# Cross-attention and feed-forward block on Trainium2: transfers in another order, the last group in halves, and the first normalisation on ScalarE from group 3 on

## Chip, cores and metric

One core of one Trainium2 chip. The metric is the device time of one execution in microseconds (us); the median over runs is compared. Engines are named TensorE (PE, its weight loads PEld), VectorE (DVE), ScalarE (ACT), GpSimd (POOL) and SyncE (SP); transfers are issued by an engine's queue, here nearly all by SP's.

## What is computed

64 sequences of 64 tokens, width 128, 16 heads of 8 features. Cut to what matters:

```python
x = x + xattn(layernorm(x), ctx, ctx, mask, key_mask)     # 16 heads, softmax over 64 keys
x = x + ffn(layernorm(x))                                 # 128 -> 512 -> 128
# xattn: Q = q Wq' + bq, K = ctx Wk' + bk, V = ctx Wv' + bv
#        softmax(where(m, -inf, Q K' / sqrt(8))) V
# ffn:   h = relu(x w1' + b1); q8(h) q8(w2)' + q16(b2), with q8 and q16 rounding to small floats
```

## The kernel before

The work is cut into 8 groups (`NG`) of 8 sequences, held as 4 tiles (`PAIRS`) of 128 tokens. A group has 8 chunks (`CH`), each half of the heads of one tile pair; there are 64 chunks (`NC`). Queries, keys and values are made in 32-bit floats and split into a 16-bit high part (ScalarE: `keys_high`, `queries_high`, `values_high`) and a low rest (DVE: `keys_low`, ...). SP's transfers put both into `k_stack` and `q_stack`, of which there are three each (`STACKS`), filled once with constants at the start (`fill_keys`, `fill_queries`, `fill_first_keys`, and two copies on GpSimd).

One chunk goes like this. `scores_for_max` (TensorE) makes scores whose row maximum DVE takes (`maxima`), about ten chunks ahead. When a group's eight are there, DVE negates them, TensorE transposes them, ScalarE writes `max_rows`, and SP puts these into `q_stack`. Then `scores` runs again with the maximum taken off, ScalarE makes `probs` and the high part `p_hi` (`exponentials`), GpSimd the rest `p_lo` (`low_probs`), TensorE multiplies by the values two chunks later (`weighted_values`), and DVE divides (`attention_out`). Four transfers (`regroup`) bring the heads of two tiles back into token order, DVE adds them (`add_attention`), and the second normalisation and the feed-forward part follow one to two groups later: `norm_stats`, `norm_variance`, GpSimd's `inverse_deviation`, `norm_apply`, `transpose_normed`, `ffn_up` four times (each followed by ScalarE's `hidden`), `ffn_down`, `ffn_out`, `add_ffn`, `store_y`. The first normalisation uses the same functions with n = 0; those with n = 1 belong to the second.

Every engine has its own program, written out by hand, in which it runs strictly in order: a loop over t (i = t // 8 is the group, n = t % 8 the chunk in it) with pieces of other groups hung on certain n. Semaphores tie the engines together. SP's loop runs over groups: keys of i + 2, regroup of the second half of i - 1, queries of i + 2, max rows of i + 1, first regroup of i, store of i - 2, loads of i + 5. An instruction that waits at the head of a queue holds back everything behind it. `keep_busy` puts products of no use on TensorE. DVE's `norm_apply` makes `(x - mean) * rstd` for four tiles, one instruction each. After chunk 63 the loops run on for two more rounds without scores (`LAST = NC + 2 * CH`), in which group 6's and group 7's feed-forward parts are done.

Line numbers that the rows name: L195 SP's transfers, L298 and L300 `inverse_deviation`, L317 GpSimd's fill, L325 `low_probs`, L454 and L461 statistics, L468 `norm_apply`, L474 low parts, L482 `maxima`, L504 `values_low`, L516 to L521 `attention_out`, L530 `add_attention`, L535 `add_ffn`, L661 `keys`, L673 `transpose_normed`, L704 `scores_for_max`, L731 `scores`, L750 `weighted_values`, L760 `ffn_up`, L772 `ffn_down`.

## Time and profile before

| | |
|---|---|
| median of 3 runs (lowest, highest) | 261.24 us (257.49, 262.52) |
| the profiled execution, its own time | 263.03 us |
| its span, first to last instruction | 261.1 us |
| mean granted clock of TensorE | 0.791 of full speed |
| busy: TensorE, its weight loads | 189.7 us (73%), 126.4 us (48%) |
| busy: DVE, ScalarE, GpSimd | 173.7 us (67%), 141.3 us (54%), 108.0 us (41%) |
| DMA read and written | 5.11 MB and 2.10 MB of HBM |

The rows of the profile come from one execution, whose times are counted from its first instruction. A row of a timeline gives start, length, engine and line, operation, what it writes and reads, its shape and how many instructions are merged, and in brackets how long the engine stood before it and what ended that.

### The profile page before, as it was taken

Reading aid. Unit: us, or ns where it says so; the run is one execution under the profiler, and the core shown is the slowest. Engines: PE = TensorE matmul, PEld = TensorE weight load, DVE = VectorE, ACT = ScalarE, POOL = GpSimd, SP = SyncE. Lnnn points to the kernel's source line nnn. Section 1 sums busy time; section 2 is a strip of 40 time slices with the busy share of each in tenths; the row PEclk is TensorE's granted clock in tenths of the full one; section 3 lists DMA queues with packets and bytes.
Section 4 is the critical chain, followed back from the end, with each engine's and each line's share of the span. In section 5 each row is a group of like instructions: output and inputs, shape, how many; then the busy total and the mean of one; then the engine's idle time right before and its main releaser. Section 6 shows DMA issues by size and latency. Waiting matters only on the chain.

```text
span 261.1 us, 7898 instructions
## 1 busy us (share of the span) xinstructions
PE 189.7 (73%) x3255; PEld 126.4 (48%) x3255; DVE 173.7 (67%) x447; ACT 141.3 (54%) x229; POOL 108.0 (41%) x108
## 2 busy tenths in 40 slices
PE   7732976369398489949957996699489759657392
PEld 2311552248367357735655675368366535532231
DVE  4879396597967967896758777795576773571401
ACT  4650172327468438745963786397458648803231
POOL 1796000516438514752545365254435535730100
PEclk9995577559869659977996899599759858958959
DMA  6440006302042131200430042113111011001011
GB/s 228 134 142 0 3 7 204 124 23 63 10 137 68 48 109 62 84 21 7 151 111 24 15 120 68 25 43 102 46 28 52 14 25 54 23 10 50 10 43 40
DMA packets 20683, 16.50 MB, mean 63 GB/s; under 512 B 10652, under 2 KB 17448, under 8 KB 20648
## 3 DMA queue, kind: packets, MB, share of 16 engines
q1 hardware_dynamic: 20264, 15.79, 19.9%
q8 instruction: 26, 0.43, 0.6%
q10 hardware_dynamic: 384, 0.21, 0.3%
q14 instruction: 9, 0.07, 0.1%
HBM read 5.11 MB, written 2.10 MB: 28 GB/s over the span
## 4 chain that ended last, share of the span: by engine, by line
DVE 29%; PE 22%; issue 18%; SPq 10%; POOL 9%; DMA 8%; ACT 2%; POOLq 1%; DVEq 0%
SPq L195 10%; DVE normed L468 7%; DVE row_max L482 6%; PE ps_c L760 5%; POOL p_lo L325 4%; PE ps_a L661 4%; DMA attn<-attn_q 4%; DMA q_stack<-q_lo 3%; PE ps_c L673 3%; DVE stats L454 3%; POOL k_stack L317 3%; DVE p_inv L519 2%; DVE x_all L530 2%; PE ps_s L704 2%; PE ps_s L731 2%
## 5 line engine op out<-in xcount | busy, mean ns | idle before, releaser
L325 POOL TENSOR_TENSOR p_lo<-probs,p_hi 128x512 f16<-128x512 f32 x64 | 74.4, 1165 | 104.4 <-ACT p_hi L396 104.4
L482 DVE TENSOR_REDUCE row_max<-ps_s 128x8 f32<-128x512 f32 x64 | 43.3, 683 | 15.1 <-PE ps_s L704 14.5
L393 ACT ACTIVATE probs<-ps_s 128x512 f32<-128x512 f32 x64 | 38.2, 596 | 10.5 <-PE ps_s L731 9.2
L704 PE MATMUL ps_s<-k_stack,q_stack 96*64 96x64 f16 x1024 | 30.6, 211 | 16.3 <-DMA q_stack<-q_lo 15.9
L468 DVE TENSOR_SCALAR normed<-x_all,mean_var,rstd 128x128 f32<-128x128 f32 x64 | 31.8, 558 | 12.5 <-POOL rstd L300 12.5
L760 PE MATMUL ps_c<-normed_t,weights_sb 128*128 128x512 f32 x58 | 37.6, 734 | 2.2 <-ACT h_q L381 1.7
L396 ACT ACTIVATE p_hi<-ps_s 128x512 f16<-128x512 f32 x64 | 37.9, 592 | 0.0
L704 PEld LDWEIGHTS ps_s<-k_stack,q_stack 96*64 96x64 f16 x1024 | 25.1, 126 | 20.7 <-DMA q_stack<-q_lo 17.2
L731 PE MATMUL ps_s<-q_stack,k_stack 98*64 98x64 f16 x1024 | 31.5, 210 | 2.1 <-DMA q_stack<-max_rows 2.1
L731 PEld LDWEIGHTS ps_s<-q_stack,k_stack 98*64 98x64 f16 x1024 | 24.0, 122 | 13.7 <-issue 8.6
L381 ACT ACTIVATE h_q<-ps_c,weights_sb 128x512 fp8e4<-128x512 f32 x29 | 19.9, 687 | 15.4 <-PE ps_c L760 15.0
L750 PE MATMUL ps_pv<-v_hi,p_hi 128*128 128x36 f16 x256 | 27.7, 186 | 0.0
L750 PEld LDWEIGHTS ps_pv<-v_hi,p_hi 128*128 128x128 f16 x256 | 23.1, 102 | 9.1 <-issue 7.4
L750 PEld LDWEIGHTS ps_pv<-v_lo,p_hi 128*128 128x128 f16 x256 | 22.3, 102 | 10.3 <-issue 9.7
L750 PE MATMUL ps_pv<-v_lo,p_hi 128*128 128x36 f16 x256 | 26.9, 182 | 0.0
L750 PE MATMUL ps_pv<-v_hi,p_lo 128*128 128x36 f16 x256 | 26.9, 182 | 0.0
L673 PE MATMUL ps_c<-first_sb,normed 128*128 128x128 f32 x32 | 8.5, 416 | 21.1 <-DVE normed L468 21.1
L750 PEld LDWEIGHTS ps_pv<-v_hi,p_lo 128*128 128x128 f16 x256 | 21.5, 99 | 0.0
L298 POOL TENSOR_SCALAR var_eps<-mean_var 128x4 f32<-128x4 f32 x16 | 5.1, 322 | 30.0 <-DVE mean_var L461 29.9
L530 DVE TENSOR_TENSOR x_all<-x_all,attn 128x256 f32<-128x256 f32 x16 | 8.2, 512 | 13.7 <-DMA attn<-attn_q 13.6
L300 POOL TENSOR_TENSOR rstd<-var_eps,minus_half 128x4 f32<-128x4 f32 x16 | 16.6, 1038 | 1.3
L454 DVE BATCH_NORM_STATS2 stats<-x_all 128x6 f32<-128x128 f32 x64 | 14.7, 282 | 3.5 <-DMA x_all<-in_x 2.9
(77 smaller groups left out, 287.0 us busy)
## 6 DMA issues: line engine op xcount, KB each, us to landing
x_all<-in_x SPq DMA_DIRECT2D x8, 256.0 KB, 3.7
ctx_all<-in_ctx_t SPq DMA_DIRECT2D x8, 256.0 KB, 3.9
k_stack<-k_hi SPq DMA_DIRECT2D x16, 128.0 KB
q_stack<-q_hi SPq DMA_DIRECT2D x16, 128.0 KB
attn<-attn_q SPq DMA_DIRECT2D x64, 32.0 KB, 1.9
out<-x_all SPq DMA_DIRECT2D x8, 256.0 KB, 2.1
k_stack<-k_lo SPq DMA_DIRECT2D x8, 128.0 KB
q_stack<-q_lo SPq DMA_DIRECT2D x8, 128.0 KB
```

The costliest lines, as they stand in the source:

```text
L195: sp.dma_start(dst, src).then_inc(signal, 16)
L325: nc.gpsimd.tensor_tensor(p_lo[:, c % 4], probs[:, c % 2], p_hi[:, c % 4], ALU.subtract).then_inc(p_lo_done, 1)
L381: nc.scalar.activation(h_q[:, c], ps, ACT.Relu, bias=b1_sb[:, c:c + 1], saturate=False).then_inc(h_done, 1)
L393: nc.scalar.activation(probs[:, c % 2], ps_s2[:, c % 2], ACT.Exp, scale=HD ** -0.5).then_inc(p_done, 1)
L396: nc.scalar.activation(p_hi[:, c % 4], ps_s2[:, c % 2], ACT.Exp, scale=HD ** -0.5).then_inc(p_hi_done, 1)
L454: nc.vector.bn_stats(stats[n][:, j], x_tile(g, j)).then_inc(bn_done[n], 1)
L468: last = nc.vector.tensor_scalar(normed[n][:, j], x_tile(g, j), mean_var[n][:, j, 0:1], rstd[n][:, j:j + 1], ALU.subtract, ALU.mult)
L482: nc.vector.tensor_reduce(row_max[:, n // 2, 8 * (n % 2):8 * (n % 2) + 8], ps_s1[:, n % 2].rearrange("p (h k) -> p h k", h=8), AX_X, ALU.m ...
L704: last = nc.tensor.matmul(part(ps_s1, half)[:, n % 2, h * S:(h + 1) * S], q_stack[g % STACKS][0:S1_ROWS, 8 * (n % 2) + h, tokens], k_stack ...
L731: last = nc.tensor.matmul(part(ps_s2, half)[:, n % 2, h * S:(h + 1) * S], k_stack[g % STACKS][0:S2_ROWS, head, tokens], q_stack[g % STACKS ...
L750: last = nc.tensor.matmul(out_cols, p[:, c % 4, u * 128:(u + 1) * 128], v[g % STACKS][:, j * HP + pair].rearrange("p b h c -> p (b h c)"), ...
L760: nc.tensor.matmul(ps, w1_sb[:, c * 128:(c + 1) * 128], normed_t[1][:], start=True, stop=True).then_inc(f1_ps, 1)
```

## The change

It has six parts.

- `norm_apply(g, 0)` leaves DVE for g >= 3. GpSimd makes `shift = -mean * rstd` in two more instructions (`norm_shift`), and ScalarE computes `rstd * x + shift` in four activations (`norm_scale`) at n = 6.
- The fill of `k_stack[2]` leaves GpSimd: ScalarE fills 8 heads in two pieces, DVE the other 8. `inverse_deviation(2, 0)` stands ahead of all `low_probs`, `norm_apply(2, 0)` ahead of `values_low(1)`. ScalarE's fills are cut in pieces and set between other work.
- SP's order: at the start the loads of group 3 and the max rows of group 0 go ahead of the keys of group 1; in the loop the store is that of group i - 3 and stands behind the keys of i + 2, and the loads stand between queries and max rows.
- `keep_busy` rises from 8 to 18 and from 8 to 12 in the start.
- In each group `weighted_values(t - 2)` at n = 7 stands ahead of `transpose_normed(i - 1, 1)`.
- After chunk 63 the program is written out: products 62 and 63 around the first up product of group 6, the ups of group 6 on two banks, two of the last four regroups from ScalarE's queue, and the second normalisation, the feed-forward part, the add and the store of group 7 in two halves of two tiles, with six `keep_busy` products between the halves.

```diff
+LG = NG - 1
...
-            return (ps_a[:], ps_s1[:, 0], ps_s1[:, 1], ps_c[:])[c] if g == NG - 1 else ps_c[:]
-        LAST = NC + 2 * CH
+            return ps_a[:] if g == NG - 2 and c % 2 == 1 else ps_c[:]
+        def last_up_bank(half, c):
+            return ((ps_s1[:, 1], ps_a, ps_s2[:, 0], ps_s1[:, 0]),
+                    (ps_a, ps_s2[:, 0], ps_s1[:, 0], ps_c))[half][c][:, 0:HT]
+        def last_down_bank(half):
+            return (ps_s1[:, 1], ps_a)[half][:, 0:HT]
+        def last_transposed_bank(half):
+            return (ps_s1[:, 0], ps_c)[half][:, 0:HT]
...
                 else:
-                    sp.wait_ge(k_set[g], 2)
+                    sp.wait_ge(k_set[g], (2, 3, 3)[g])
...
-            def regroup(g, two):
+            def regroup(g, two, both=range(2)):
...
                     sp.wait_ge(x1_done, 2 * (g - 1) + two + 1)
-                for heads in range(2):
+                for heads in both:
...
                 load(out[:, g * PAIRS:(g + 1) * PAIRS], x_all[:, g * PAIRS:(g + 1) * PAIRS], y_out)
+            def store_last(half):
+                sp.wait_ge(y_done, NG + half)
+                tiles = slice(LG * PAIRS + 2 * half, LG * PAIRS + 2 * half + 2)
+                load(out[:, tiles], x_all[:, tiles], y_out)
...
             load_ctx(2)
-            load_keys(1)
...
             load_max_rows(0)
+            load_keys(1)
...
-            for i in range(NG + 2):
+            for i in range(NG):
...
                     load_keys(i + 2)
+                if group(i - 3):
+                    store_y(i - 3)
...
                     load_queries(i + 2)
-                if group(i + 1):
-                    load_max_rows(i + 1)
-                if group(i):
-                    regroup(i, 0)
-                if group(i - 2):
-                    store_y(i - 2)
...
                     load_ctx(i + 5)
-            sp.wait_ge(y_out, 16 * NG)
+                if group(i + 1):
+                    load_max_rows(i + 1)
+                regroup(i, 0)
+            store_y(LG - 2)
+            regroup(LG, 1, range(1))
+            store_y(LG - 1)
+            store_last(0)
+            store_last(1)
+            sp.wait_ge(y_out, 16 * (NG + 1))
...
                 nc.gpsimd.tensor_tensor(rstd[n][:], var_eps[n][:], minus_half[:], ALU.pow).then_inc(rstd_done[n], 1)
+            def norm_shift(g):
+                nc.gpsimd.tensor_scalar(neg_mean[:], mean_var[0][:, :, 0], -1.0, None, ALU.mult).then_inc(neg_mean_done, 1)
+                pool.wait_ge(neg_mean_done, g - 2)
+                pool.wait_ge(rstd_done[0], g + 1)
+                nc.gpsimd.tensor_tensor(shift[:], neg_mean[:], rstd[0][:], ALU.mult).then_inc(shift_done, 1)
...
             inverse_deviation(1, 0)
-            pool.wait_ge(halves_in, 16)
-            for half in range(2):
-                nc.gpsimd.tensor_copy(k_stack[2][:, half * HP:(half + 1) * HP].rearrange("p h (b s) -> p (h b) s", s=S),
-                                      halves_sb[:, 128 + S:128 + 2 * S].unsqueeze(1)
-                                      .broadcast_to([128, HP * 2 * PAIRS, S])).then_inc(k_set[2], 1)
+            inverse_deviation(2, 0)
...
-            for t in range(LAST):
+            for t in range(NC):
...
-                if t < NC:
...
-                if t == 0:
-                    inverse_deviation(2, 0)
+                low_probs(t)
...
                     inverse_deviation(i + 3, 0)
+                    norm_shift(i + 3)
...
                     inverse_deviation(i - 1, 1)
+            for half in range(2):
+                pool.wait_ge(mv_done[1], PAIRS * LG + 2 * (half + 1))
+                if half == 0:
+                    pool.wait_ge(normed_done[1], LG)
+                nc.gpsimd.tensor_scalar(var_eps[1][:, 2 * half:2 * half + 2], mean_var[1][:, 2 * half:2 * half + 2, 1], EPS,
+                                        None, ALU.add).then_inc(var_done[1], 1)
+                pool.wait_ge(var_done[1], NG + half)
+                nc.gpsimd.tensor_tensor(rstd[1][:, 2 * half:2 * half + 2], var_eps[1][:, 2 * half:2 * half + 2],
+                                        minus_half[:, 0:2], ALU.pow).then_inc(rstd_done[1], 1)
...
                 nc.scalar.copy(ffn16[:].rearrange("p j d -> p (j d)"), ps_c[:]).then_inc(ffn16_done, 1)
+            def norm_scale(g):
+                act.wait_ge(normed_t_ps[0], g)
+                act.wait_ge(shift_done, g - 2)
+                for j in range(PAIRS):
+                    last = nc.scalar.activation(normed[0][:, j], x_all[:, g * PAIRS + j], ACT.Identity,
+                                                bias=shift[:, j:j + 1], scale=rstd[0][:, j:j + 1])
+                last.then_inc(normed_done[0], 1)
+            def last_normed_out(half):
+                act.wait_ge(normed_t_ps[1], NG + half)
+                nc.scalar.copy(normed_t[1][:, half * HT:half * HT + HT], last_transposed_bank(half)).then_inc(normed_t_ready[1], 1)
+            def last_hidden(half, c):
+                act.wait_ge(f1_ps, 4 * (LG + half) + c + 1)
+                act.wait_ge(f2_ps, LG)
+                nc.scalar.activation(h_q[:, c, half * HT:half * HT + HT], last_up_bank(half, c), ACT.Relu,
+                                     bias=b1_sb[:, c:c + 1], saturate=False).then_inc(h_done, 1)
+            def last_ffn_out(half):
+                act.wait_ge(f2_ps, NG + half)
+                nc.scalar.copy(ffn_last[:, 2 * half:2 * half + 2].rearrange("p j d -> p (j d)"),
+                               last_down_bank(half)).then_inc(ffn16_done, 1)
...
             keys_high(1)
+            fill_keys(1, HP, HP + 4)
...
+            values_high(0)
...
-            values_high(0)
-            fill_keys(1, HP, H)
+            fill_keys(1, HP + 4, H)
+            fill_keys(2, 0, 4)
...
             values_high(1)
-            for t in range(LAST):
+            fill_keys(2, 4, HP)
+            for t in range(NC):
...
                     values_high(i + 2)
+                if group(i + 3) and n == 6:
+                    norm_scale(i + 3)
...
                     keys_high(i + 3)
+            hidden(LG - 1, 0, up_bank(LG - 1, 0))
+            act.wait_ge(attn_q_done, PAIRS * NG)
+            act.wait_ge(x1_done, 2 * LG)
+            for half in range(2):
+                act.dma_start(part(attn, half)[:, 1, :, S:2 * S],
+                              part(attn_q, 1)[:, 1, :, 2 * half + 1]).then_inc(attn_in, 16)
+            for c in range(1, 4):
+                hidden(LG - 1, c, up_bank(LG - 1, c))
+            ffn_out(LG - 1)
+            for half in range(2):
+                last_normed_out(half)
+                for c in range(4):
+                    last_hidden(half, c)
+                last_ffn_out(half)
...
+            def last_stats(half):
+                dve.wait_ge(x1_done, 2 * LG + half + 1)
+                if half == 0:
+                    dve.wait_ge(mv_done[1], PAIRS * LG)
+                for j in (2 * half, 2 * half + 1):
+                    nc.vector.bn_stats(stats[1][:, j], x_tile(LG, j)).then_inc(bn_done[1], 1)
+            def last_variance(half):
+                dve.wait_ge(bn_done[1], PAIRS * LG + 2 * (half + 1))
+                dve.wait_ge(normed_done[1], LG)
+                for j in (2 * half, 2 * half + 1):
+                    nc.vector.bn_aggr(mean_var[1][:, j], stats[1][:, j]).then_inc(mv_done[1], 1)
+            def last_apply(half):
+                dve.wait_ge(normed_t_ps[1], LG)
+                dve.wait_ge(rstd_done[1], NG + half)
+                for j in (2 * half, 2 * half + 1):
+                    last = nc.vector.tensor_scalar(normed[1][:, j], x_tile(LG, j), mean_var[1][:, j, 0:1],
+                                                   rstd[1][:, j:j + 1], ALU.subtract, ALU.mult)
+                last.then_inc(normed_done[1], 1)
+            def add_last_ffn(half):
+                dve.wait_ge(ffn16_done, NG + half)
+                xs = x_all[:, LG * PAIRS + 2 * half:LG * PAIRS + 2 * half + 2]
+                nc.vector.tensor_tensor(xs, xs, ffn_last[:, 2 * half:2 * half + 2], ALU.add).then_inc(y_done, 1)
...
             set_key_mask()
-            fill_first_keys()
+            fill_half_keys(0, 0)
...
             fill_queries(1)
-            fill_values(1)
...
             norm_variance(2, 0)
+            fill_values(1)
+            norm_apply(2, 0)
...
-            norm_apply(2, 0)
-            for t in range(LAST):
+            fill_half_keys(2, HP)
+            for t in range(NC):
...
                     norm_variance(i + 3, 0)
-                if group(i + 3) and n == 5:
-                    norm_apply(i + 3, 0)
...
                     add_ffn(i - 3)
-                if t == CH * (NG + 1) + 5:
-                    add_ffn(NG - 1)
...
+            attention_out(LG, 2)
+            add_attention(LG, 0)
+            last_stats(0)
+            last_variance(0)
+            add_ffn(LG - 2)
+            attention_out(LG, 3)
+            last_apply(0)
+            add_attention(LG, 1)
+            last_stats(1)
+            last_variance(1)
+            add_ffn(LG - 1)
+            last_apply(1)
+            add_last_ffn(0)
+            add_last_ffn(1)
...
+                elif c >= 2:
+                    pe.wait_ge(h_done, 4 * g + c - 1)
...
+            def last_transposes(half):
+                pe.wait_ge(normed_done[1], NG + half)
+                if half == 1:
+                    pe.wait_ge(ffn16_done, LG)
+                bank = last_transposed_bank(half)
+                for j in range(2):
+                    last = nc.tensor.transpose(bank[:, j * 128:(j + 1) * 128], normed[1][:, 2 * half + j], id_sb)
+                last.then_inc(normed_t_ps[1], 1)
+            def last_up(half, c):
+                pe.wait_ge(normed_t_ready[1], NG + half)
+                nc.tensor.matmul(last_up_bank(half, c), w1_sb[:, c * 128:(c + 1) * 128],
+                                 normed_t[1][:, half * HT:half * HT + HT], start=True, stop=True).then_inc(f1_ps, 1)
+            def last_down(half):
+                pe.wait_ge(h_done, 4 * (NG + half))
+                bank = last_down_bank(half)
+                nc.tensor.matmul(bank, ones_rows[0:1], b2_q[:, 0:2].rearrange("p j d -> p (j d)"), start=True, stop=False,
+                                 skip_group_check=True)
+                for j in range(2):
+                    for c in range(4):
+                        last = nc.tensor.matmul(bank[:, j * D:(j + 1) * D],
+                                                h_q[:, c, half * HT + j * 128:half * HT + (j + 1) * 128],
+                                                w2_q[:, c * D:(c + 1) * D], start=False, stop=(c == 3), skip_group_check=True)
+                last.then_inc(f2_ps, 1)
...
             keys(1)
-            keep_busy(8)
+            keep_busy(18)
...
             values(1)
-            keep_busy(8)
-            for t in range(LAST):
+            keep_busy(12)
+            for t in range(NC):
...
                     values(i + 2)
+                if t >= 2:
+                    weighted_values(t - 2)
...
                     transpose_normed(i - 1, 1, ps_c)
-                if 0 <= t - 2 < NC:
-                    weighted_values(t - 2)
...
                     keys(i + 3)
+            weighted_values(NC - 2)
+            ffn_up(LG - 1, 0, up_bank(LG - 1, 0))
+            weighted_values(NC - 1)
+            for c in range(1, 4):
+                ffn_up(LG - 1, c, up_bank(LG - 1, c))
+            ffn_down(LG - 1)
+            last_transposes(0)
+            for c in range(4):
+                last_up(0, c)
+            last_down(0)
+            keep_busy(6)
+            last_transposes(1)
+            for c in range(4):
+                last_up(1, c)
+            last_down(1)
```

The order of the programs shows three of these places. SP in its round for group 3, before, from its last transfer of the round ahead on: `out` is the store, `attn` a regroup, `km` the key mask row.

```order
L195 DMA out<-x_all 128x512
L195 DMA x_all<-in_x 128x512
L195 DMA ctx_all<-in_ctx_t 128x512
L195 DMA k_stack<-km 1x16x512
L195 DMA k_stack<-k_hi 8x16x512 x2
L195 DMA k_stack<-k_lo 8x16x512
L195 DMA attn<-attn_q 64x2x64 x4
L195 DMA q_stack<-q_hi 8x16x512 x2
L195 DMA q_stack<-q_lo 8x16x512
```

SP in the same round, after the change:

```order
L213 DMA k_stack<-km 1x16x512
L213 DMA k_stack<-k_hi 8x16x512 x2
L213 DMA k_stack<-k_lo 8x16x512
L213 DMA out<-x_all 128x512
L213 DMA attn<-attn_q 64x2x64 x4
L213 DMA q_stack<-q_hi 8x16x512 x2
L213 DMA q_stack<-q_lo 8x16x512
```

The store has moved from the head of the round to behind the keys, and it is that of the same group 0.

DVE at the start, from the queries of group 1 to the keys of group 2, before:

```order
L474 SCALAR_TENSOR_TENSOR q_lo<-ps_a,first_sb,q_hi 128x512
L550 COPY q_stack<-halves_sb 128x8192
L562 COPY v_hi<-halves_sb 128x1152
L562 COPY v_lo<-halves_sb 128x1152
L504 TENSOR_TENSOR v_lo<-ps_pv,v_hi 64x32x2x8 x2
L454 BN_STATS stats<-x_all 128x6 x4
L461 BN_AGGR mean_var<-stats 128x2 x4
L504 TENSOR_TENSOR v_lo<-ps_a,v_hi 64x32x2x8 x2
L468 TENSOR_SCALAR normed<-x_all,mean_var,rstd 128x128 x4
L550 COPY q_stack<-halves_sb 128x8192
```

and after:

```order
L554 SCALAR_TENSOR_TENSOR q_lo<-ps_a,first_sb,q_hi 128x512
L656 COPY q_stack<-halves_sb 128x8192
L584 TENSOR_TENSOR v_lo<-ps_pv,v_hi 64x32x2x8 x2
L534 BN_STATS stats<-x_all 128x6 x4
L541 BN_AGGR mean_var<-stats 128x2 x4
L668 COPY v_hi<-halves_sb 128x1152
L668 COPY v_lo<-halves_sb 128x1152
L548 TENSOR_SCALAR normed<-x_all,mean_var,rstd 128x128 x4
L584 TENSOR_TENSOR v_lo<-ps_a,v_hi 64x32x2x8 x2
L662 COPY k_stack<-halves_sb 128x4096
L656 COPY q_stack<-halves_sb 128x8192
```

The value fills (v_hi, v_lo from halves_sb) stand between the statistics and `normed` now, and one fill of `k_stack` has come in.

## Rows read from the trace of the kernel before

**Rows 1.** The page's chain that ended last, its shares of the span by line.

```profile
SPq L195 10%; DVE normed L468 7%; DVE row_max L482 6%; PE ps_c L760 5%; POOL p_lo L325 4%; PE ps_a L661 4%; DMA attn<-attn_q 4%; DMA q_stack<-q_lo 3%; PE ps_c L673 3%; DVE stats L454 3%; POOL k_stack L317 3%; DVE p_inv L519 2%; DVE x_all L5
```

**Rows 2.** SP's waits: engine, line, waited for, us in total, times, longest us.

```profile
SPq L195 <- DVE x_all L535: 55.2, 8, 10.7
...
SPq L195 <- ACT k_stack L346: 23.1, 2, 20.6
```

**Rows 3.** The waits of all engines, the same columns: TensorE before `scores_for_max`.

```profile
PE ps_s L704 <- DMA q_stack<-q_lo: 15.9, 6, 3.7
```

**Rows 4.** Timeline of the start: start us, length us, engine, line, operation.

```profile
16.56 7.13 POOL L317 COPY k_stack<-halves_sb 128x4096 f16<-128x4096 f16 x2
...
16.71 7.58 DVE L468 TENSOR_SCALAR normed<-x_all,mean_var,rstd 128x128 f32<-128x128 f32 x4 [1.27 <-POOL rstd L300]
...
40.64 1.21 SPq L195 DMA_DIRECT2D q_stack<-max_rows  x2
...
44.65 0.44 PE L731 MATMUL ps_s<-q_stack,k_stack 98*64 98x64 f16 x16 [2.14 <-DMA q_stack<-max_rows]
```

**Rows 5.** Timeline of DVE and TensorE, 5 to 55 us, the same columns.

```profile
5.83 1.21 DVE L556 COPY k_stack<-halves_sb 128x4096 f16<-128x4096 f16 x1
...
35.69 0.74 DVE L474 SCALAR_TENSOR_TENSOR q_lo<-ps_a,first_sb,q_hi 128x512 f16<-128x512 f32 x1
...
48.88 1.87 DVE L468 TENSOR_SCALAR normed<-x_all,mean_var,rstd 128x128 f32<-128x128 f32 x4 [5.45 <-POOL rstd L300]
...
54.61 1.09 PE L673 MATMUL ps_a<-first_sb,normed 128*128 128x128 f32 x4 [6.55 <-DVE k_lo L474]
```

**Rows 6.** Timeline of group 3's end: TensorE, SP, DVE.

```profile
133.94 0.44 PE L731 MATMUL ps_s<-q_stack,k_stack 98*64 98x64 f16 x16
137.84 0.44 PE L704 MATMUL ps_s<-k_stack,q_stack 96*64 96x64 f16 x16 [3.46 <-DMA q_stack<-q_lo]
...
142.35 2.06 PE L661 MATMUL ps_a<-ctx_all,first_sb 128*128 128x512 f32 x2
...
134.80 0.61 SPq L195 DMA_DIRECT2D q_stack<-q_lo  x1
...
139.88 1.11 DVE L468 TENSOR_SCALAR normed<-x_all,mean_var,rstd 128x128 f32<-128x128 f32 x4
140.90 1.39 DVE L504 TENSOR_TENSOR v_lo<-ps_a,v_hi 64x512 f16<-64x512 f32 x2
```

**Rows 7.** Windows: span, us, busy us of the engines, clock, DMA share, GB/s.

```profile
128.00:131.00 3.00, 3.00 (x66) 2.10 (x60) 2.14 (x5) 2.73 (x5) 1.87 (x3) 1.00 0.66 207
142.40:144.30 1.90, 1.90 (x6) 0.45 (x3) 0.61 (x1) 0.38 (x1) 0.00 (x0) 0.50 0.22 52
...
121.20:146.20 25.00, 20.63 (x404) 14.56 (x403) 17.92 (x55) 16.12 (x28) 11.68 (x13) 0.86 0.26 77
```

**Rows 8.** Timeline of the end: DVE, SP, TensorE, DVE.

```profile
228.40 2.72 DVE L468 TENSOR_SCALAR normed<-x_all,mean_var,rstd 128x128 f32<-128x128 f32 x4 [2.31 <-POOL rstd L300]
...
239.11 2.55 SPq L195 DMA_DIRECT2D attn<-attn_q  x4
...
240.40 1.12 PE L760 MATMUL ps_c<-normed_t,weights_sb 128*128 128x512 f32 x2 [0.78 <-ACT h_q L381]
...
250.25 3.62 PE L760 MATMUL ps_s<-normed_t,weights_sb 128*128 128x512 f32 x4
...
257.91 0.69 DVE L535 TENSOR_TENSOR x_all<-x_all,ffn 128x512 f32<-128x512 f32 x1 [10.32 <-ACT ffn L387]
```

**Rows 9.** Groups by shape, ScalarE (mean ns, idle before), and GpSimd's L298 (min, median, max).

```profile
L343 ACT ACTIVATE k_hi<-ps_a,first_sb 128x512 f16<-128x512 f32 x6 | 4.1, 687 | 11.3 <-PE ps_a L661 11.3
...
L403 ACT ACTIVATE warm<-warm 128x1 f32<-128x1 f32 x1 | 0.2, 202 | 0.0
...
L298 POOL TENSOR_SCALAR var_eps<-mean_var x16: 223/228/1322, 5.8 to 244.4; 128x4 f32<-128x4 f32 x16
```

**Rows 10.** Timeline of DVE at the end of group 2.

```profile
113.89 2.06 DVE L468 TENSOR_SCALAR normed<-x_all,mean_var,rstd 128x128 f32<-128x128 f32 x4
```

20 lines of the change are left out of this document (11 added, 9 removed).

## Prediction

> **What bounds the kernel now.** I read the page first: no engine is full (the table above), and the chain that ended last spends its largest single line on SP's issues, 10% [rows 1]. That says: look for waits, not for work. The waits of SP name two blockages [rows 2]. SP waits 55.2 us for `add_ffn` (x_all L535), because `store_y(i-2)` stands in SP's only queue ahead of the key and query transfers of the next group; and 20.6 us in one piece for ScalarE's fill of `k_stack`, which `load_keys(1)` needs. The waits of all engines show what the first costs: TensorE stands six times, 15.9 us, before a score product because `q_stack` has not landed [rows 3].
>
> Then I read the timeline in three stretches.
>
> Start (0 to 55 us). GpSimd fills `k_stack[2]` for 7.13 us from 16.56, and beside it DVE's four `normed` instructions take 7.58 us [rows 4]; the same four take 1.11 us elsewhere [rows 6]. Max rows of group 0 leave SP at 40.64 only, behind `load_keys(1)` and two loads, and the first `scores` runs at 44.65 [rows 4]. Then DVE waits 5.45 us for rstd of group 2, which GpSimd starts only after its first `low_probs`, and TensorE stands 6.55 us until 54.61 [rows 5].
>
> Steady groups. From one group's first `low_probs` to the next's, group 3 takes 25.0 us [rows 7]. In it TensorE is ready for `scores_for_max(40)` just behind `scores(30)` (133.94 + 0.44), but the queries left SP at 134.80 to 135.41, so it starts at 137.84. After that DVE's chain (row maximum, `attention_out`, `norm_apply`, `values_low`) ends at 142.29, and `keys(6)` follows at 142.35 with 2.06 us [rows 6]. Its clock there is 0.50 of full speed, 1.2 GHz, after TensorE had stood; in the dense stretch before it is 1.00, 2.4 GHz [rows 7]. A product of the same size takes 1.12 us in such a stretch (L760 at 240.40 [rows 8]); for `keys`, the second of a pair, I take 1.06.
>
> End. From the last `norm_apply` of group 6 (228.40) to the last add (257.91) everything is serial: 2.72 us of normed, 4 DMA issues of 2.55 us, four up products of which two take 3.62 us, a relu, a down product, a copy, an add [rows 8].
>
> **Start, edit by edit.** (a) GpSimd's fill goes: eight heads move to ScalarE in two pieces (GpSimd's two copies take 7.13 us [rows 4], 3.6 each; I take 1.8 per piece on ScalarE too), eight to DVE (1.21 us by the like row [rows 5]). DVE's `normed(1)` ends at 16.7 + 1.1 = 17.8 instead of 24.3, and the transposes start behind the first two `scores_for_max`, at 18.05 instead of 24.3: 6.3 us. (b) TensorE no longer stands there, the ten added heat products of about 0.24 us end near 16.9, before the transfer they cover, so I expect the upper clock after it; `values(0)` and `queries(1)`, each of the size of the product above, then save 0.9 apiece (2.06 against 1.12), the bias product and four score steps some 0.5 together: 2.3, with 0.2 for the maxima that no longer wait. DVE reaches `queries_low(1)` at 35.69 - 6.3 - 2.5 = 26.9 [rows 5]. (c) From there to the end of `keys_low(2)`, which releases TensorE at 54.61, DVE took 18.8 us with the 5.45 us wait in it. rstd(2) now stands ahead of `low_probs(0)`; the wait shrinks to about 0.5, `normed` loses 0.8 (1.87 against 1.11), the half fill adds 1.21: 14.3. So 41.2, and with a little loss between instructions 41.5, against 54.5: **13.0 us**. (d) The other road is shorter: max rows are written about 28.1 (queries_high at 24.0, then 3.6 us of fills and the copy) and leave at once, since keys(1) now stand behind them: 40.64 becomes 28.2. `scores_for_max(8)` needs keys(1) and queries(1), 4.6 us of issues later plus landing: about 36.4, still ahead of 41.5. If the clock stays low, (b) is lost and the term is 11.0.
>
> The Trainium skill, SBUF — State Buffer, section "Who interferes with whom", has DVE and GpSimd share one pair of ports, which the first comer holds for its whole instruction. It speaks against half of (a), since a DVE copy holds GpSimd off as well. The trace agrees in both directions: 7.58 us of normed beside the fill [rows 4], and a var_eps of 1.32 us at most, where 0.23 is usual [rows 9]. By the rule the two value fills ahead of `norm_apply(2,0)` could cost rstd(2) up to 0.9 us; the start would be 12.6 instead of 13.0.
>
> **Steady groups.** (e) `norm_apply(g,0)` leaves DVE for g = 3 to 7. It costs 1.11 us alone and 2.06 us where it meets GpSimd [rows 6, 10]. In group 0 it lies on the DVE chain to `keys(3)` at its long price: 1.6 us after small waits. In group 1 DVE waits for rstd anyway: 0.4. In group 2: 1.1. (f) ScalarE gets four activations of 128x128. The trace has none: one column costs 0.20, 512 columns with a bias 0.69 [rows 9]; I take 0.4 each, 1.6 us per group, bounds 0.8 and 2.8. It sits behind `max_rows_out` and ahead of `exponentials(8i+7)`, whose p_lo is used two chunks later, and TensorE stands there for normed anyway; cover 2 to 3 us, so zero now, and 1 us a group at the upper bound (5 us). (g) GpSimd gets two instructions on 128x4, 0.23 each [rows 9], some 0.6 us with their semaphores, before `low_probs(8i+4)`: covered by the two-chunk lag.
>
> The Trainium skill, ScalarE: Activation LUTs, section "What ACT_TABLE_LOAD costs", prices an activation with two pointer operands at 280 + 93 ns plus 0.833 ns a column. As an estimate from that page four would take 1.64 us with their overlap; the sum would be the same, and no run here shows that price yet.
>
> (h) SP's order. In groups 3 to 5 the store stood first: keys left after it, then the regroup of heads, then queries. Now keys leave when k_lo exists, `store_y(i-3)` follows on an add that is done by then, the regroup leaves when `attn_q` is ready (about 127.1 instead of 130.0), and queries leave about 3 us earlier, landing at 134.5 where TensorE is ready at 134.4. So the row maximum is read at 134.9, and then 0.7 + 1.0 (`attention_out`) + 1.6 (`normed`, between 1.11 and the contended 2.06 [rows 6, 10]) + 1.39 (`values_low`) + 1.06 (`keys(6)`, full clock) ends at 140.7 to 141.0 against 144.41: **3.4 us a group**, three groups, 10.0 rounded down. One of the waits of [rows 3], in group 1, stays: no store stood before it, only a row of SP's own issues. Group 6 gets 0.7, for `weighted_values` that no longer stand behind the transposes. Sum of (e) to (h): 1.6 + 0.4 + 1.1 + 10.0 + 0.7 = **13.8 us**.
>
> **End.** GpSimd still gates the last whole `norm_apply` (228.40 to 231.12). `attention_out(7,3)` moves from 239.08 to 236.6, since product 62 runs ahead of the first up product and 63 right behind it. Two of the four regroups go through ScalarE's queue: 1.3 us instead of 2.55, landed at 239.8 instead of 242.9. But TensorE becomes the limit: the ups of group 6 wait for ScalarE, which issues its two DMAs between hidden 0 and 1, and its down product ends at 241.8 instead of 243.7. Then half 0: transposes and copy to 242.9, four half ups at 0.55 to 245.2, down at 246.4; six heat products 1.4 to 247.8; half 1: 0.7 + 2.2 + 0.4 + 0.75 to 251.9, copy and add 0.85, to 252.8 against 258.6: **5.8 us**. At 1.2 GHz the half ups cost 2 us more each time: 2.5. Without the heat products in the way: 7.2.
>
> **Sum.** 13.0 + 13.8 + 5.8 = 32.6. The profiled execution took 263.03 us (span 261.1): 263.0 - 32.6 = 230.4. That execution lies 1.8 us above the median of the three runs shown, 261.24, which themselves spread over 5 us; I say 230.
>
> **Rivals.** A, the forecast: 225 to 235, chance 0.57.
> B, the stall moves: with queries early, `norm_apply(i-1,1)` meets GpSimd's `low_probs` in each group (2.06 us in group 2, 2.72 at the end, against 1.11 [rows 6, 8, 10]) and `keys` stay at 1.2 GHz. 2.0 us less in each of groups 3 to 5, 0.5 in group 2: 237. For it: every `keys` product at a group's end is slow now. Against: the 3.46 us stand that drops the clock goes. 0.17. The port lock of the Trainium skill's SBUF page is the same mechanism.
> C, the start is sized wrong: keys(1) and queries(1) now leave behind the max rows, 12 heat products hold TensorE up to 5.4 us at the low clock (8 take 3.6), and (b) fails. 9 instead of 13: 234 to 235; with half of B, 238. 0.10.
> D, the clock: with fewer stands it keeps 2.4 GHz through the group changes, which also shortens two score steps and the first up product by about 0.9 us in six groups: 225, and 222 with the quicker end. 0.12.
> E, slower: ScalarE's norm on the queue ahead of `exponentials(8i+7)`. Each of five groups would have to lose over 6.5 us to undo 32.6; the activations themselves, at 2.8 us and with no cover, give 14 us and 244. So it decides only if they also wait 4 us or more for GpSimd's shift, which stands three chunks earlier on its engine; 7.5 us a group would give 268. 0.02.
> F, no change because the transfers were hidden anyway: against it stand the waits of [rows 3]. About 259; 0.02.
>
> **Range.** A with B, C and D: 222 to 239; E and F lie outside. Measurement can tell about 2%. Faster 0.96, same 0.02, slower 0.02.
>
> **What would show it.** Start: normed(1) about 1.1 us, first `scores` at 31 to 33, transposes of group 2 near 41.5. Steady: no q_stack wait in groups 3 to 5, period 21 to 22; `keys` at 1.06 us. SP's wait for x_all near zero until the end. End: 24 us from the last whole `norm_apply` to the last add instead of 29.5. Wrong if the first transposes of group 2 come after 44, if `scores_for_max(40)` still waits over 2 us, or if `normed` on DVE is above 2 us everywhere.

## The result, and the profile after

| | before | changed | ratio, 95% interval |
|---|---|---|---|
| first timing, median | 261.88 us | 240.12 us (238.62 to 240.66) | 0.9249 [0.9114, 0.9383] |
| again (e8) | 261.82 us | 238.52 us | 0.9048 [0.8995, 0.9100] |
| once more (e17) | 262.06 us | 239.65 us | 0.9092 [0.8987, 0.9198] |
| span of the profiled execution | 261.1 us | 238.1 us | |

The change is faster by 7.5% to 9.5%, but the first timing lies 10 us above the forecast of 230, and one above the range's end of 239; the later two are at 238.5 and 239.7. The medians count every execution, the ratios only those within 1.5% of the fastest of their kernel, so below I compare by the ratios (1% is 2.6 us). The three ratios of this one kernel differ by up to 0.020, or 5 us, so runs that were not timed in the same rounds can be told apart only roughly. In the profiled executions 23.0 us went where the sum had 32.6.

Where they went: GpSimd's first `low_probs` of groups 1 and 7, of before and then of the changed kernel (start, length, engine, line).

```profile
74.97 1.16 POOL L325 TENSOR_TENSOR p_lo<-probs,p_hi 128x512 f16<-128x512 f32 x1 [5.11 <-ACT p_hi L396]
...
215.17 1.16 POOL L325 TENSOR_TENSOR p_lo<-probs,p_hi 128x512 f16<-128x512 f32 x1 [3.90 <-ACT p_hi L396]
```

```profile
62.05 1.16 POOL L354 TENSOR_TENSOR p_lo<-probs,p_hi 128x512 f16<-128x512 f32 x1 [1.77 <-ACT p_hi L457]
...
196.89 1.43 POOL L354 TENSOR_TENSOR p_lo<-probs,p_hi 128x512 f16<-128x512 f32 x1 [3.54 <-ACT p_hi L457]
```

Start and group 0 gave 74.97 - 62.05 = 12.9 us (forecast 13.0 + 1.6). Groups 1 to 6 gave 140.2 - 134.84 = 5.4 (forecast 0.4 + 1.1 + 10.0 + 0.7 = 12.2). From 215.17 and 196.89 to the ends: 45.9 - 41.2 = 4.7 (forecast 5.8). The middle holds 6.8 of the 9.6 us that are missing.

**Waits.** The page's chain, and the waits of SP and TensorE, of the changed kernel; they answer to [rows 1 to 3].

```profile
SPq L213 9%; DVE row_max L562 7%; DMA q_stack<-q_lo 6%; PE ps_c L880 6%; DVE normed L548 5%; PE ps_a L779 4%; POOL p_lo L354 4%; PE ps_s L822 4%; DVE v_lo L584 4%; PE ps_s L849 3%; DVE q_stack L656 3%; DVE p_inv L599 3%; DVE stats L534 2%; DVE attn_q L601 2%; POOL rstd L327 2%
```

```profile
SPq L213 <- DVE x_all L615: 28.9, 7, 5.8
...
SPq L213 <- ACT k_stack L384: 2.6, 1, 2.6
SPq L213 <- DVE k_stack L662: 2.4, 1, 2.4
```

```profile
PE ps_c L791 <- DVE normed L548: 13.2, 7, 3.6
PE ps_s L822 <- DMA q_stack<-q_lo: 8.5, 5, 4.0
```

SP's 20.6 us piece on ScalarE's fill is 2.6 and 2.4 now. Its wait for `add_ffn` halved (55.2 to 28.9) and stands behind the keys now; the forecast had it near zero. TensorE's wait for q_stack fell from 15.9 to 8.5 us, not to the one wait of group 1 that the forecast left. The 13.2 us on the line above it is the stand of TensorE in front of the second normalisation's transposes.

**Start.** Timeline of DVE, TensorE and SP, 16 to 44 us; it answers to [rows 4, 5].

```profile
16.53 1.11 DVE L548 TENSOR_SCALAR normed<-x_all,mean_var,rstd 128x128 f32<-128x128 f32 x4 [1.27 <-POOL rstd L327]
...
26.08 0.74 DVE L554 SCALAR_TENSOR_TENSOR q_lo<-ps_a,first_sb,q_hi 128x512 f16<-128x512 f32 x1
26.74 2.28 DVE L656 COPY q_stack<-halves_sb 128x8192 f16<-128x8192 f16 x1
...
33.62 1.11 DVE L548 TENSOR_SCALAR normed<-x_all,mean_var,rstd 128x128 f32<-128x128 f32 x4 [1.27 <-POOL rstd L327]
...
37.34 3.24 DVE L656 COPY q_stack<-halves_sb 128x8192 f16<-128x8192 f16 x1
40.51 1.40 DVE L668 COPY v_hi<-halves_sb 128x1152 f16<-128x1152 f16 x1
...
32.56 0.44 PE L849 MATMUL ps_s<-q_stack,k_stack 98*64 98x64 f16 x16
...
43.21 1.09 PE L791 MATMUL ps_a<-first_sb,normed 128*128 128x128 f32 x4 [3.49 <-DVE k_lo L554]
...
27.25 1.22 SPq L213 DMA_DIRECT2D q_stack<-max_rows  x2
```

Normed of group 1 takes 1.11 us instead of 7.58, q_lo starts at 26.08 (said: 26.9), the first `scores` at 32.56 (said: 31 to 33). Up to 37 us all is as forecast or earlier. Then `fill_queries(2)` takes 3.24 us where `fill_queries(1)` takes 2.28 in the same view, and the copy into v_hi 1.40 where the next one takes 0.45. Both lie beside `low_probs` of chunks 0 and 1. The transposes of group 2 come at 43.21 instead of 41.5.

**End of group 3.** Timeline of TensorE, DVE and SP; it answers to [rows 6]. L822 at 121.26 is `scores_for_max(40)`; the rows at 144.40 and 169.16 are the same place in groups 4 and 5.

```profile
121.26 0.44 PE L822 MATMUL ps_s<-k_stack,q_stack 96*64 96x64 f16 x16
...
125.60 0.66 PE L791 MATMUL ps_c<-first_sb,normed 128*128 128x128 f32 x4 [1.89 <-DVE normed L548]
126.91 1.93 PE L779 MATMUL ps_a<-ctx_all,first_sb 128*128 128x512 f32 x2 [0.66 <-DVE v_lo L584]
...
144.40 0.44 PE L822 MATMUL ps_s<-k_stack,q_stack 96*64 96x64 f16 x16 [0.73 <-DMA q_stack<-q_lo]
...
169.16 0.44 PE L822 MATMUL ps_s<-k_stack,q_stack 96*64 96x64 f16 x16 [2.19 <-DMA q_stack<-q_lo]
...
120.54 1.03 DVE L577 CAST neg_max<-shifted 128x64 f16<-128x64 f32 x1
...
123.67 1.87 DVE L548 TENSOR_SCALAR normed<-x_all,mean_var,rstd 128x128 f32<-128x128 f32 x4
125.47 1.39 DVE L584 TENSOR_TENSOR v_lo<-ps_a,v_hi 64x512 f16<-64x512 f32 x2
...
118.10 0.61 SPq L213 DMA_DIRECT2D q_stack<-q_lo  x1
```

The queries have left SP at 118.71, 2.6 us before their use, and the wait of 3.46 us is gone. But TensorE now stands 1.89 us for normed and 0.66 for v_lo, and `keys(6)` takes 1.93 us behind that, not 1.06. A group later the same place reads 1.12 us for the transposes and 2.08 for the keys. The wait for q_stack is gone in group 3 alone: it is 0.73 us in group 4 and 2.19 in group 5, where 2.46 and 3.68 were before. Over the stretch that the table of stages below calls groups 3 to 5, TensorE stands 16.2 us before and 9.1 in the changed kernel: 9.6 and 2.9 for q_stack, 6.6 and 4.5 for normed, 0 and 1.5 for v_lo. That is 7.1 less, but it is busy 61.2 us there instead of 59.8 with nearly the same work, and 5.7 us are gained.

**Head of group 3.** Windows of 5 us from the end of `keys(5)`, at 119.4 and at 105.4: before, then changed (engines as in [rows 7], the clock is the number before the last two).

```profile
119.00:124.00 5.00, 5.00 (x84) 3.17 (x84) 3.75 (x10) 3.46 (x7) 1.35 (x2) 0.76 0.00 0
```

```profile
105.00:110.00 5.00, 5.00 (x80) 3.27 (x80) 3.24 (x9) 2.97 (x6) 1.15 (x1) 0.50 0.30 86
```

Behind the stand the changed kernel's clock is at 0.50, 1.2 GHz, for the whole stretch, and in the kernel before it was higher (0.76): the group's first steps are slower than they were. This group is the extreme. Over the 5 us behind each of the last four `keys` the clock was 0.81, 0.80, 0.92 and 1.00 before; in the three profiles of the changed kernel it lies between 0.50 and 0.83. Why it comes back later there, no run shows.

**The moved normalisation.** ScalarE's four activations, by shape (busy, mean ns, idle before):

```profile
L431 ACT ACTIVATE normed<-x_all,shift,rstd 128x128 f32<-128x128 f32 x20 | 8.2, 480 | 0.0
```

**End.** Timeline of DVE, ScalarE and TensorE; it answers to [rows 8].

```profile
211.54 2.72 DVE L548 TENSOR_SCALAR normed<-x_all,mean_var,rstd 128x128 f32<-128x128 f32 x4 [2.31 <-POOL rstd L327]
...
235.45 0.43 DVE L641 TENSOR_TENSOR x_all<-x_all,ffn_last 128x256 f32<-128x256 f32 x1 [4.94 <-ACT ffn_last L447]
...
219.65 1.52 ACTq L510 DMA_DIRECT2D attn<-attn_q  x2
221.27 0.69 ACT L419 ACTIVATE h_q<-ps_a,weights_sb 128x512 fp8e4<-128x512 f32 x1 [2.37 <-PE ps_c L880]
...
222.01 1.12 PE L880 MATMUL ps_a<-normed_t,weights_sb 128*128 128x512 f32 x2 [1.24 <-ACT h_q L419]
```

From the last whole `norm_apply` to the last add it is 235.88 - 211.54 = 24.3 us (said: 24). ScalarE's two issues at 219.65 stand ahead of a relu, and TensorE stands 1.24 us for it; e12 takes this up.

### The profile page after: what moved, and what is told of

The parts are those of the page before. It is cut to its first block, busy times and chain, and to the rows that moved or that the text cites. A ratio compares the mean times of both kernels' runs of the same rounds, so it can differ in the third digit from the quotient of the medians.

```text
span 238.1 us, 7989 instructions
## 1 busy us (share of the span) xinstructions
PE 189.0 (79%) x3284; PEld 125.0 (53%) x3284; DVE 165.8 (70%) x429; ACT 153.0 (64%) x258; POOL 105.8 (44%) x118
## 4 chain that ended last, share of the span: by engine, by line
DVE 33%; PE 27%; issue 10%; DMA 9%; SPq 9%; POOL 7%; ACT 2%; ACTq 1%; POOLq 0%; DVEq 0%
SPq L213 9%; DVE row_max L562 7%; DMA q_stack<-q_lo 6%; PE ps_c L880 6%; DVE normed L548 5%; PE ps_a L779 4%; POOL p_lo L354 4%; PE ps_s L822 4%; DVE v_lo L584 4%; PE ps_s L849 3%; DVE q_stack L656 3%; DVE p_inv L599 3%; DVE stats L534 2%; DVE attn_q L601 2%; POOL rstd L327 2%
## 5 line engine op out<-in xcount | busy, mean ns | idle before, releaser
L354 POOL TENSOR_TENSOR p_lo<-probs,p_hi 128x512 f16<-128x512 f32 x64 | 75.5, 1182 | 79.0 <-ACT p_hi L457 78.6
L822 PE MATMUL ps_s<-k_stack,q_stack 96*64 96x64 f16 x1024 | 29.7, 208 | 9.9 <-DMA q_stack<-q_lo 8.5
L880 PE MATMUL ps_c<-normed_t,weights_sb 128*128 128x512 f32 x52 | 36.5, 790 | 0.5 <-ACT normed_t L396 0.3
L822 PEld LDWEIGHTS ps_s<-k_stack,q_stack 96*64 96x64 f16 x1024 | 24.3, 123 | 12.9 <-DMA q_stack<-q_lo 9.7
L849 PEld LDWEIGHTS ps_s<-q_stack,k_stack 98*64 98x64 f16 x1024 | 24.3, 123 | 12.4 <-issue 8.9
L868 PEld LDWEIGHTS ps_pv<-v_hi,p_hi 128*128 128x128 f16 x256 | 22.5, 100 | 10.6 <-issue 8.3
L868 PEld LDWEIGHTS ps_pv<-v_lo,p_hi 128*128 128x128 f16 x256 | 21.9, 100 | 10.8 <-issue 10.6
L419 ACT ACTIVATE h_q<-ps_c,weights_sb 128x512 fp8e4<-128x512 f32 x26 | 17.9, 687 | 14.4 <-PE ps_c L880 14.3
L868 PEld LDWEIGHTS ps_pv<-v_hi,p_lo 128*128 128x128 f16 x256 | 21.3, 98 | 0.0
L548 DVE TENSOR_SCALAR normed<-x_all,mean_var,rstd 128x128 f32<-128x128 f32 x40 | 16.5, 473 | 6.8 <-POOL rstd L327 6.7
L769 PE MATMUL ps_s<-heat 128*128 128x512 f16 x59 | 17.4, 440 | 1.4 <-DVE heat L682 1.4
L791 PE MATMUL ps_c<-first_sb,normed 128*128 128x128 f32 x28 | 6.9, 392 | 13.2 <-DVE normed L548 13.2
L779 PE MATMUL ps_a<-ctx_all,first_sb 128*128 128x512 f32 x12 | 12.3, 1129 | 5.2 <-DVE v_lo L584 5.2
L327 POOL TENSOR_TENSOR rstd<-var_eps,minus_half 128x4 f32<-128x4 f32 x15 | 15.6, 1037 | 1.2
## 6 DMA issues: line engine op xcount, KB each, us to landing
x_all<-in_x SPq DMA_DIRECT2D x8, 256.0 KB, 3.8
ctx_all<-in_ctx_t SPq DMA_DIRECT2D x8, 256.0 KB, 3.9
out<-x_all SPq DMA_DIRECT2D x7, 256.0 KB, 2.0
```

Source lines behind the costliest of these rows:

```text
L327: nc.gpsimd.tensor_tensor(rstd[n][:], var_eps[n][:], minus_half[:], ALU.pow).then_inc(rstd_done[n], 1)
L354: nc.gpsimd.tensor_tensor(p_lo[:, c % 4], probs[:, c % 2], p_hi[:, c % 4], ALU.subtract).then_inc(p_lo_done, 1)
L548: last = nc.vector.tensor_scalar(normed[n][:, j], x_tile(g, j), mean_var[n][:, j, 0:1], rstd[n][:, j:j + 1], ALU.subtract, ALU.mult)
L779: nc.tensor.matmul(key_bank(g), wk_sb, ctx_all[:, g], start=True, stop=True).then_inc(k_ps, 1)
L822: last = nc.tensor.matmul(part(ps_s1, half)[:, n % 2, h * S:(h + 1) * S], q_stack[g % STACKS][0:S1_ROWS, 8 * (n % 2) + h, tokens], k_stack ...
L849: last = nc.tensor.matmul(part(ps_s2, half)[:, n % 2, h * S:(h + 1) * S], k_stack[g % STACKS][0:S2_ROWS, head, tokens], q_stack[g % STACKS ...
```

## The experiments

The theory after reading the trace: two costs sit at every group change, the clock that falls while TensorE stands for normed, and DVE's normed running beside `low_probs`. The rival: the parts of the change are simply worth less than the forecast gave them. I use one yardstick for stages: the time from the copy of max rows in one group to that in the next, from ScalarE's timeline.

| us | to the copy for group 1 | groups 1 to 6, one by one | groups 3 to 5 | rest |
|---|---|---|---|---|
| before | 66.8 | 21.6 23.9 26.5 23.5 26.1 19.6 | 76.0 | 53.2 |
| changed | 56.0 | 20.4 23.3 23.5 22.2 24.6 19.9 | 70.3 | 48.2 |
| e5, clock held | 57.6 | 20.6 21.3 20.7 21.5 21.4 20.0 | 63.6 | 43.8 |
| e7, both | 56.1 | 20.2 21.1 20.7 21.1 20.6 19.1 | 62.4 | 46.4 |

The forecast had 76.0 - 10.0 = 66.0 for groups 3 to 5. The table has one profile of each kernel. Three profiles of the changed kernel give 70.3, 70.8 and 70.8 for groups 3 to 5, and e11, whose program is the same there, 68.4, so I read no difference under about 2.5 us in that column.

### One part undone, or one part alone (e1 to e4, e11)

e1: the normalisation back on VectorE.

```diff
-                if group(i + 3) and n == 6:
-                    norm_scale(i + 3)
...
+                if group(i + 3) and n == 5:
+                    norm_apply(i + 3, 0)
```

> The changed kernel with one part undone: the first normalisation of groups 3 to 7 is back on VectorE at chunk 5 (norm_apply), norm_scale and norm_shift are gone. By the prediction's step (e) VectorE's queue ahead of the second normalisation is what sets the end of each group, so 2.06 us per group come back in five groups, at most 10 us, and the second normalisation starts later by as much. Rival: the second normalisation waits for its variance and its deviation on GpSimd anyway, then the move is hidden and this run stays within 2 us of the changed kernel (240.1). I expect half of the sum, 4 to 5 us: 244 to 245, a ratio to the kernel before of about 0.94.

243.88 us, 0.9292 [0.9221, 0.9363]; span 241.0. Part (e) is worth 2.9 us by the spans. By the ratios it is 1.1, 6.4 or 5.2 us, against the changed kernel's three timings in turn. The expected half of the bound of 10 us lies inside that spread.

e2: the changed kernel with the old order on SP. e3: the kernel before with the new one.

```diff
-                if group(i - 3):
-                    store_y(i - 3)
                 if group(i - 1):
                     regroup(i - 1, 1)
...
                 regroup(i, 0)
+                if group(i - 2):
+                    store_y(i - 2)
+                if group(i + 5):
+                    load_x(i + 5)
+                    load_ctx(i + 5)
```

> The changed kernel with SyncE's loop in the order of before (store and the loads of group i+5 behind the first regrouping), all else as changed. By the prediction's step (h) the order is worth most of 3.4 us in each of groups 3 to 5, so this run would be 8 to 10 us above the changed kernel (248 to 250). The trace of the changed kernel shows 3.6 us in these three groups for all parts together, so the theory now (the stand for the second normalisation and the half clock behind it were left where they were) says 2 to 4 us: 242 to 244, with the wait for q_stack back at 3 us at the end of groups 3 to 5.

> The kernel before with one part added: SyncE's loop in the changed order. The prediction's step (h) gives it about 3.4 us in each of groups 3 to 5, some 10 us (ratio 0.96). The theory now: the wait for q_stack shrinks from 3.5 to about 1 us, but VectorE's norm_apply of group i+3 (2.06 us) then stands ahead of the second normalisation, TensorE waits for that instead, and the keys stay at the lower clock; 3 to 4 us in all (ratio 0.985 to 0.99).

e2: 242.23 us, 0.9224 [0.9161, 0.9288], from 0.7 us below the changed kernel to 4.6 above it, by the three timings; its groups 3 to 5 take 73.8 us, 3.5 more, and the waits for q_stack at their ends are back, 3.70, 2.20 and 3.74 us. e3: 258.0 us, 0.9811 [0.9727, 0.9894], 4.9 us better than before (2.8 to 7.2 by the interval); its groups 3 to 5 take 72.1 us, 3.9 less. So the order alone is worth about half of the 10 us that step (h) gave it, at most. e3's waits show where the rest is:

```profile
PE ps_c L674 <- DVE normed L469: 26.3, 8, 4.9
...
PE ps_s L705 <- DMA q_stack<-q_lo: 6.8, 5, 2.7
```

q_stack's wait fell by 9.1 us (15.9 to 6.8) and the wait for the second normed, 21.1 us before, rose by 5.2. The order removes one stand and makes another longer. In the same run all six pairs of `keys` products in the timeline take 2.07 to 2.08 us, the length of the lower clock.

e4: only the start changed. e11: the changed kernel with the end of before.

> The kernel before with only the start changed (no fill of k_stack[2] on GpSimd, rstd(2) early, the fills split between ScalarE and VectorE, max rows ahead of keys(1) on SyncE, 18 and 12 products to hold the clock). The prediction gives the start 13.0 us and 1.6 in group 0; the trace of the changed kernel shows 12.9 for both, with the fills of queries(2) and values(2) at 3.24 and 1.40 us beside low_probs. If the start stands alone, this run ends 12.5 to 13 us before the kernel before (ratio 0.95 to 0.955) and its first low_probs of group 1 begins near 62. If the later groups give part of it back (DMA queues, waits), less: 8 to 10 us.

> The changed kernel with the end of before (the last group whole, two more groups of loop steps), all else as changed. The prediction gives the halves 5.8 us; from the copy of max rows of group 7 to the end the profiles show 53.2 us before and 48.2 after, 5.0 us. If the end stands alone: 5 us more than the changed kernel, about 243.5, a ratio of 0.925, and again 53 us from that copy to the end.

e4: 248.3 us, 0.9439 [0.9355, 0.9522], 14.7 us with 2.2 either way; its span is 11.9 below. The start keeps its worth when it stands alone. e11: 243.36 us, 0.9305 [0.922, 0.939]; the rest behind the last copy is 52.9 us again, 4.7 above the changed kernel's 48.2. The ratio says 1.5 to 6.7, by the three timings. The profiles put the end close to the 5.8 us that it was given.

### The clock held, the contention taken away (e5 to e8)

e5: six products that nobody reads, into a bank that is free there, ahead of the transposes. The two waits only keep them from writing over what is still to be read.

```diff
+            def hold_clock(g, count):
+                pe.wait_ge(max_rows_ready, min(g + 3, NG))
+                pe.wait_ge(ffn16_done, g)
+                for _ in range(count):
+                    nc.tensor.matmul(ps_c[:], heat[:, 0:128], heat[:], start=True, stop=True)
...
                 if group(i - 1) and n == 7:
+                    hold_clock(i - 1, 6)
                     transpose_normed(i - 1, 1, ps_c)
```

e6: `low_probs` of chunk 6 behind normed.

```diff
                 if c >= 4:
                     pool.wait_ge(pv_ps, c - 3)
+                if c % CH == 6 and c > CH:
+                    pool.wait_ge(normed_done[1], c // CH)
```

> The changed kernel with six products of heat into the free bank ps_c at chunk 7 of each group, ahead of the transposes of the second normalisation, where TensorE stands idle 1.6 to 3.6 us; no result depends on them. Rival B of the prediction (the keys at a group's end stay at the lower clock): the stand lowers the clock, then transposes of 1.12 us, keys of 2.08 and the first part of ffn_up of 2.07 follow at half speed where 0.60, 1.06 and 1.13 are seen at the full one, 2.5 us in each of up to seven group changes. If the clock is the cause of the missing time, the rows fall to these values and the kernel gains 6 to 12 us (228 to 234). If what TensorE waits for there (low part of the values, q_stack, max rows) ends last anyway, the rows get shorter but the time stays within 2 us of the changed kernel.

> The changed kernel with one wait added on GpSimd: low_probs of chunk 6 of each group starts only when VectorE's second normalisation is done, so that the two no longer run side by side. In the changed kernel these four instructions take 1.67 to 1.94 us beside low_probs where 1.11 is seen alone. If that contention is on the path at each group's end, 0.6 to 0.8 us come back per group, 3.5 to 5 us in all (235 to 237). If low_probs then falls on the low part of the values instead, which the next keys wait for, the contention has only moved: within 1.5 us of the changed kernel.

> Both edits: six products ahead of the second transposes, and low_probs of chunk 6 behind the second normalisation. If both causes are real and separate their gains add (8 to 15 us, 225 to 232); if the wait on VectorE only sets how long the stand is, and the clock is what costs, it is as the run with the products alone.

> The changed kernel itself, unedited, timed in the same rounds as the three variants, as their yardstick: 240 us, ratio 0.917 to 0.925; its stages from one copy of max rows to the next within 0.5 us of the first profile's (20.4, 23.3, 23.5, 22.2, 24.6, 19.9).

| | median us | ratio, 95% interval |
|---|---|---|
| e8, changed | 238.52 | 0.9048 [0.8995, 0.9100] |
| e5, clock held | 229.77 | 0.8805 [0.8766, 0.8844] |
| e6, contention away | 235.29 | 0.8915 [0.8854, 0.8976] |
| e7, both | 226.29 | 0.8643 [0.8597, 0.8688] |

All four were timed in the same rounds. By the ratios holding the clock gives 6.4 us, taking the contention away 3.5, and both together 10.6, about their sum; the intervals do not meet. e5 shows group 3's end and its head (a window from the start of `keys(5)`) like this:

```profile
121.25 1.46 PE L775 MATMUL ps_c<-heat 128*128 128x512 f16 x6
123.21 0.66 PE L797 MATMUL ps_c<-first_sb,normed 128*128 128x128 f32 x4 [0.51 <-DVE normed L548]
...
124.52 1.12 PE L785 MATMUL ps_a<-ctx_all,first_sb 128*128 128x512 f32 x2 [0.65 <-DVE v_lo L584]
```

```profile
103.00:108.00 5.00, 4.80 (x84) 2.83 (x85) 3.65 (x10) 3.66 (x7) 2.08 (x3) 1.00 0.26 64
```

The keys take 1.12 us and the clock is 1.00 where it was 0.50. TensorE waits as long for v_lo as before (0.65 against 0.66): nothing on the other engines became faster here, only what stands behind the stand. The six products do not always find the upper clock. They take 1.46 us at three of the seven places, and 2.1 to 2.7 us at the other four, where the clock had already fallen. Behind them it is 1.00 over the 5 us at the heads of groups 2 to 5 all the same. So they hold the clock or bring it back before the work that counts. Over groups 3 to 5 TensorE now stands 4.0 us and is busy 59.6, of which some 5.6 are the added products: the rest of its work takes about 54.0 us, where it took 61.2 in the changed kernel. For e6, the groups of `normed` on DVE, in the changed kernel and in e6:

```profile
L548 DVE TENSOR_SCALAR normed<-x_all,mean_var,rstd 128x128 f32<-128x128 f32 x40 | 16.5, 473 | 6.8 <-POOL rstd L327 6.7
```

```profile
L550 DVE TENSOR_SCALAR normed<-x_all,mean_var,rstd 128x128 f32<-128x128 f32 x40 | 11.1, 342 | 6.7 <-POOL rstd L327 6.7
```

473 to 342 ns each, 5.4 us in all over these 40, of which 3.5 reached the end by the ratio: the contention did not just move to v_lo. The profile of e6 comes from an execution of 237.31 us, only 2.6 us below the changed kernel's. There groups 3 to 5 take 70.0 us, as before (70.3), and 2.0 of the 2.6 lie behind the last copy of max rows. So that the contention costs something is shown, but not that it is what groups 3 to 5 lack.

### Did the kernel before have the same lost clock? (e9)

e9: `hold_clock` in the kernel before, nothing else.

> The kernel before with six products of heat into ps_c ahead of the transposes of the second normalisation, nothing else. In the changed kernel they were worth 8.8 us. If the lower clock at each group's end cost the kernel before as much, this run is 6 to 9 us faster than it (ratio 0.965 to 0.975), and half of what the prediction gave to the transfers' order was never theirs. If in the kernel before the stand for q_stack (3.5 us per group, not filled here) drops the clock again or ends last anyway, under 4 us (ratio above 0.985).

256.0 us, 0.9691 [0.9607, 0.9774]: 8.1 us by the ratio, which rests on three executions of 251.6 to 253.5 us; the other three took 258.5 to 261.6, and all six together gain 5.6 us in the mean. TensorE's wait for q_stack and its timeline at the end of group 3 in e9, from an execution of 260.06 us:

```profile
PE ps_s L710 <- DMA q_stack<-q_lo: 16.1, 8, 3.8
```

```profile
134.61 0.64 PE L710 MATMUL ps_s<-k_stack,q_stack 96*64 96x64 f16 x16 [3.78 <-DMA q_stack<-q_lo]
...
137.19 2.74 PE L657 MATMUL ps_c<-heat 128*128 128x512 f16 x6
...
140.98 1.29 PE L667 MATMUL ps_a<-ctx_all,first_sb 128*128 128x512 f32 x2
```

The wait for q_stack is what it was (16.1 against 15.9), and this stand drops the clock: the six products take 2.74 us behind it, 1.46 where the clock is full. By the keys the clock is back (1.29 us against 2.06 in [rows 6]). Groups 1 to 6 of this execution are 4.9 us shorter than before, and the start and the rest behind the last copy 2.0 longer. So holding the clock gains something in the kernel before as well, 5.6 to 8.1 us in the timings and 3.0 in this profile, and it can be done without touching the transfers. It is not the order's to give: in e3 the clock is low at the keys behind the stand for normed, and in e9 it has fallen behind the stand for q_stack.

### The start (e10)

This kernel leaves out 480 of the 512 columns of the low part of `probs` in chunks 0 and 1; they stay zero.

```diff
+                cols = slice(0, 32 if c < 2 else 512)
-                nc.gpsimd.tensor_tensor(p_lo[:, c % 4], probs[:, c % 2], p_hi[:, c % 4], ALU.subtract)
+                nc.gpsimd.tensor_tensor(p_lo[:, c % 4, cols], probs[:, c % 2, cols], p_hi[:, c % 4, cols], ALU.subtract)
```

> The changed kernel with low_probs of chunks 0 and 1 subtracting 32 of 512 columns, the rest of their p_lo left at zero (so a part of the low products of two chunks is left out). In the changed kernel fill_queries(2) takes 3.24 us and the copy into v_hi 1.40 beside these two, where 2.28 and 0.45 are seen alone, and keys_low(2) ends at 43.1 instead of the predicted 41.5. If that contention is the start's missing 1.6 us, the fills are short, group 1 starts 1.5 to 1.9 us earlier and the kernel ends by as much earlier. If something else sets the start of group 1 (q_stack, the transposes of group 2), under 0.5 us.

```profile
39.02 2.33 DVE L659 COPY q_stack<-halves_sb 128x8192 f16<-128x8192 f16 x1
...
41.27 0.45 DVE L671 COPY v_hi<-halves_sb 128x1152 f16<-128x1152 f16 x1
```

The fills are short again. From the first copy of max rows to the copy for group 1 it takes 27.5 us, 1.8 less than in the changed kernel (29.3). But group 1 then takes 22.0 instead of 20.4, with a wait for q_stack of 5.17 us where the changed kernel has 4.02, and the time is 238.47 us, 0.9122 [0.9039, 0.9205], the same as the changed kernel's. The start's missing 1.6 us is this contention. In this profile group 1 takes the same 1.6 us back, so removing it gained nothing.

### Is the order worth more when the clock is held? (e13 to e18)

e15 is e7 again; e14 is e7 with SP's old order, e13 with the normalisation back on VectorE. e17 and e18 are the changed kernel and e2 again, timed in the same rounds.

> The run with both edits (clock held, low_probs of chunk 6 behind the second normalisation), with the first normalisation of groups 3 to 7 back on VectorE. With the clock lost it was worth about 3 us. If the lower clock had covered the rest of what step (e) gives, 5 to 8 us are lost here (ratio 0.885 to 0.895); if VectorE's queue ahead of the second normalisation is covered by the wait for its deviation, again 2 to 3 us (0.872 to 0.876).

> The run with both edits, with SyncE's loop in the order of before. If the transfers' order of step (h) has its worth once the clock is held, 5 to 10 us are lost (ratio 0.885 to 0.90), with the wait for q_stack at 3 us again at the end of groups 3 to 5. If the order is worth nothing beside the rest, as in the run with the lost clock, within 1.5 us of the run with both edits (0.86 to 0.87).

> The run with both edits once more, unedited, as the yardstick of the other three: ratio 0.86 to 0.87.

> The changed kernel itself, unedited, as the yardstick of the run with the old order of transfers: ratio 0.905 to 0.915.

> The changed kernel with SyncE's loop in the order of before, now in the same rounds as the changed kernel. If the lower clock at the group changes takes away half of what the order is worth: 2.5 to 5 us slower than it (ratio 0.915 to 0.93). If the order is worth as much as with the clock held, 9 us (0.94); if nothing, the same.

| | median us | ratio, 95% interval |
|---|---|---|
| e15, both | 229.02 | 0.8663 [0.8570, 0.8756] |
| e13, normalisation on VectorE | 231.18 | 0.8807 [0.8744, 0.8869] |
| e14, old order | 236.35 | 0.9002 [0.8939, 0.9066] |
| e17, changed | 239.65 | 0.9092 [0.8987, 0.9198] |
| e18, old order | 241.92 | 0.9259 [0.9192, 0.9325] |

With the clock held the order is worth 0.0339 of 262 us, 8.9 us, with it lost 0.0167, 4.4 us. The second pair's intervals touch, so the ratios alone do not show that the two differ. The stages do: groups 3 to 5 take 70.2 us in e14 against 63.1 in e15, 7.1 more, and 74.3 in e18 against 70.8 in e17, 3.5 more, as in e2. About twice as much, then, and even so less than the 10.0 of step (h) in these groups. The waits of TensorE in e17, then e18:

```profile
PE ps_c L791 <- DVE normed L548: 14.3, 7, 3.6
...
PE ps_s L822 <- DMA q_stack<-q_lo: 5.6, 5, 2.7
```

```profile
PE ps_s L821 <- DMA q_stack<-q_lo: 11.9, 5, 4.0
PE ps_c L790 <- DVE normed L547: 11.1, 7, 3.6
```

The order takes 6.3 us of waiting away at q_stack and gives 3.2 back at normed. In e14 the old order's stand for q_stack comes ahead of the heat products and drops the clock by itself:

```profile
118.97 0.64 PE L829 MATMUL ps_s<-k_stack,q_stack 96*64 96x64 f16 x16 [3.72 <-DMA q_stack<-q_lo]
...
121.93 2.38 PE L776 MATMUL ps_c<-heat 128*128 128x512 f16 x6
```

The six products take 2.38 us there and 1.46 in e5. Part (e) is worth 3.8 us by the ratios with the clock held (intervals touch), within what it was with the clock lost: I had asked whether the lower clock covered more of it, and nothing here shows that it did.

### The end, and the fastest version (e12, e16)

Two runs of one kernel, e7 with `hidden(6,1)` ahead of ScalarE's two DMA issues:

```diff
             hidden(LG - 1, 0, up_bank(LG - 1, 0))
+            hidden(LG - 1, 1, up_bank(LG - 1, 1))
             act.wait_ge(attn_q_done, PAIRS * NG)
```

> The run with both edits (0.8643) and one more: ScalarE's hidden(6,1) ahead of its two DMA issues at the end instead of behind them. In that run ScalarE stood 3.1 us before hidden(6,1) while the issues waited for the last attention output, TensorE stood 2.46 us for it and ran everything up to last_down(0) at the lower clock. If this is on the path that ends last, 2 to 4 us come back (ratio 0.85 to 0.857); if the second half of the last group (its regrouping and normalisation) sets the end alone, nothing.

> The run with both edits and hidden(6,1) ahead of ScalarE's DMA issues once more, now in the same rounds as the run without. By the profiles (46.4 against 41.5 us from the copy of max rows of group 7 to the end) it is 4 to 5 us faster (ratio 0.845 to 0.85); by the medians of the two calls the same.

ScalarE in e15 and in e16:

```profile
205.41 1.41 ACTq L512 DMA_DIRECT2D attn<-attn_q  x2
206.92 0.69 ACT L421 ACTIVATE h_q<-ps_a,weights_sb 128x512 fp8e4<-128x512 f32 x1 [2.24 <-PE ps_c L888]
```

```profile
203.87 0.69 ACT L421 ACTIVATE h_q<-ps_a,weights_sb 128x512 fp8e4<-128x512 f32 x1 [0.56 <-PE ps_a L889]
203.99 1.52 ACTq L513 DMA_DIRECT2D attn<-attn_q  x2
```

From the last copy of max rows to the end it is 41.5 us in e12 and in e16, against 46.4 and 45.5 in e7 and e15: 4.0 to 4.9 us. In e5, which lacks this edit too, it is 43.8, so part of that may be scatter. The times: e12 226.16 us, 0.8634 [0.8562, 0.8705], as e7's 0.8643; e16 223.84 us, 0.8561 [0.8499, 0.8624], 2.7 us below e15 with intervals that touch. The profiles speak for a gain, the timings alone don't settle it. This is the fastest kernel of the study at 223.8 and 226.2 us, 14 to 16 below the changed kernel's first median.

## Why the prediction missed, point by point

- **(a), (b), the start up to 37 us: right.** Normed 1.11 us, upper clock for `values(0)` and `queries(1)`, q_lo 0.8 us earlier than said.
- **(c): its number missed by 1.7 us** (43.21 for 41.5). The mechanism that I named for the first fill, DVE and GpSimd holding each other off, came back in the fills of group 2, since `low_probs(0)` and `(1)` now lie beside them. I had priced that only for the value fills ahead of `norm_apply(2,0)`. e10 shows it. The Trainium skill, SBUF — State Buffer, section "Who interferes with whom", says of this pair that one waits until the other's whole instruction is through; the fills of 3.24 and 1.40 us agree, each about 0.95 longer than beside nothing, a little less than a whole `low_probs` of 1.16.
- **(d): right,** 27.25 for 28.2.
- **(e): not contradicted.** The forecast gave it 3.1 us in groups 0 to 2; undone, it costs 2.9 us by the spans and 1.1 to 6.4 by the ratios (e1), 3.8 with the clock held (e13).
- **(f): 1.64 us a group against an estimate of 1.6, and no cost seen.** The Trainium skill's price (ScalarE: Activation LUTs, section "What ACT_TABLE_LOAD costs"), from which four were estimated at 1.64, is met by the rows of L431, mean 480 ns each.
- **(g):** no run takes it out by itself; TensorE waits 0.9 us in all for a `p_lo` in the changed kernel, which leaves it little to cost.
- **(h): this is the step that failed.** Its 3.4 us a group were 10.0 in three groups; the stage table has 5.7 for all parts there (76.0 to 70.3). The first half held in group 3, where the queries land in time and the 3.46 us wait is gone; in groups 4 and 5 0.73 and 2.19 us of it stay. The second half, 1.6 for normed, 1.39 for `values_low` and 1.06 for `keys(6)` at the full clock, took the clock to be full once the q_stack stand was away. It left out the other stand, for normed, which was already 21.1 us in all before and grows when q_stack's goes (e3: 26.3); of groups 3 to 5 it still takes 4.5 us here. Step (f) had counted on that very stand, with 2 to 3 us of cover, so the two steps did not fit together. In group 3 the pieces are: keys 1.93 for 1.06, normed 1.87 for 1.6, a neg_max cast of 1.03 where 0.19 is seen without GpSimd, and the head of the group at 1.2 GHz. With the clock held (e5) groups 3 to 5 take 63.6 us and so beat the forecast's 66.0, and the time is 229.8: the clock alone returns 6.7 us where 4.3 were missing. How much of these groups the contention of DVE and GpSimd takes stays open. It is worth 3.5 us of the whole kernel, and the profile of e6 does not show them here (70.0).
- **The end: 4.7 for 5.8,** and 24.3 us from normed to the last add for 24.
- **Rival B** had the mechanism, keys at 1.2 GHz and normed beside `low_probs`, and was given 0.17 and 237 us. Its argument against, "the 3.46 us stand that drops the clock goes", is where the forecast went wrong: the stand goes and the clock falls all the same, in group 3 behind 1.89 us of standing for normed and 0.66 for v_lo. B and the start's 1.7 us together give 239, one below what was timed first. **Rival D**, the clock kept, is e5: 229.8 us, and the 225 it was priced at took (h) as done. Its "222 with the quicker end" does not come out of the terms given, which make it 223.6.
- **The signs.** Transposes of group 2 at 43.21, no wait at `scores_for_max(40)` and normed between 1.11 and 2.72 us: none of the three signs of being wrong came. Four of the expected ones failed: no q_stack wait in groups 3 to 5 (0.73 and 2.19 in two of them), the period of 21 to 22 us (22.2 to 24.6 here, by the copies of max rows), keys at 1.06 us and SP's wait for x_all near zero.

## What to carry to other kernels

Ask of each slow product which stand comes right before it, and whether the edit removes that one. When an edit ends one wait, look for the next one on the same engine: in e3 the wait for normed grew as the one for q_stack went, and the clock at the keys stayed low. A few products that nobody reads, in a bank that is free there, are worth trying at such a place before the transfers are reordered. Two edits that shorten the same stretch need not be a sum: in groups 3 to 5 the order was worth 3.5 us with the clock lost and 7.1 with it held.

## What was not expected

The clock's fall reached further than the stand. At the end of group 2 the changed kernel's TensorE stood 1.02 us for q_stack, 1.01 for normed and 0.65 for v_lo, with work between them; the first 5 us of group 3 then ran at 0.50, and at 1.00 with the six products. In e5, e10, e12 and e18 the first copy of max rows came at 28.3 to 28.4 us and in e17, the unedited changed kernel, at 29.7, where the other kernels with the new start have 26.7 to 27.1, with no edit to explain it; so single profiles of the start agree only to 1.6 us, and once 3.
